# The 16 heads' score sums and the spreading of the attention as full 128x128 products

## The edit

A new tile `head_of_all` holds `head_of` eight times, side by side, made once by a copy on GpSimd. With it as the stationary operand the head sums come out on all 128 partitions, each head's row eight times. The minimum, the exponential, its sum, the reciprocal and the scaling are done on 128 partitions instead of 16. The spreading has a 128x128 stationary operand in place of a 16x128 one; its moving operand is the first 16 columns of the full identity, which picks the first 16 rows.

```diff
-        low = sb("low", [H, 1])
-        prob = sb("prob", [H, H])
-        row_sum, inv_sum = sb("row_sum", [H, 1]), sb("inv_sum", [H, 1])
-        spread = sb("spread", [H, GROUP, H])
+        head_of_all = sb("head_of_all", [P, GROUP, H])
+        low = sb("low", [P, 1])
+        prob = sb("prob", [P, H])
+        row_sum, inv_sum = sb("row_sum", [P, 1]), sb("inv_sum", [P, 1])
+        spread = sb("spread", [P, GROUP, H])
...
             def sum_scores(b):
+                if b == 0:
+                    pe.wait_ge(*heads_set.at(0))
                 pe.wait_ge(*score_part_made.at(b))
-                pe.matmul(d_high[0:H, 0, 0:H], head_of, score_part[:, :], start=True, stop=True).then_inc(score_done.sem, 1)
+                pe.matmul(d_high[:, 0, 0:H], head_of_all[:, :, :], score_part[:, :], start=True, stop=True).then_inc(score_done.sem, 1)
...
                 pe.wait_ge(*spread_made.at(b))
-                pe.matmul(d_high[:, 0, 0:H], spread[:, :, :], ident[0:H, 0:H], start=True, stop=True).then_inc(spread_done.sem, 1)
+                pe.matmul(d_high[:, 0, 0:H], spread[:, :, :], ident[:, 0:H], start=True, stop=True).then_inc(spread_done.sem, 1)
...
                 act.wait_ge(*low_made.at(b))
-                act.activation(prob[:, :], d_high[0:H, 0, 0:H], ACT.Exp, scale=-1.0, bias=low[:, 0:1],
+                act.activation(prob[:, :], d_high[:, 0, 0:H], ACT.Exp, scale=-1.0, bias=low[:, 0:1],
                                accum_out=row_sum[:, 0:1]).then_inc(prob_made.sem, 1)
...
-                dve.tensor_reduce(low[:, :], d_high[0:H, 0, 0:H], AX.X, ALU.min).then_inc(low_made.sem, 1)
+                dve.tensor_reduce(low[:, :], d_high[:, 0, 0:H], AX.X, ALU.min).then_inc(low_made.sem, 1)
...
-                dve.tensor_scalar(spread[:, :, :], prob[:, :].unsqueeze(1).to_broadcast([H, GROUP, H]), inv_sum[:, 0:1], None,
+                dve.tensor_scalar(spread[:, :, :], prob[:, :].unsqueeze(1).to_broadcast([P, GROUP, H]), inv_sum[:, 0:1], None,
                                   ALU.mult).then_inc(spread_made.sem, 1)
...
+            def set_heads():
+
+                pool.wait_ge(constants_in.sem, 16)
+                pool.tensor_copy(head_of_all[:, :, :], head_of.unsqueeze(1).to_broadcast([P, GROUP, H])).then_inc(heads_set.sem, 1)
...
-            root("1", 0); split_low(pool, "fk"); root("1", 1); split_low(pool, "fv"); mix_low(pool, 0, "r")
+            root("1", 0); split_low(pool, "fk"); root("1", 1); split_low(pool, "fv"); set_heads(); mix_low(pool, 0, "r")
```

More of the change, by code:

```diff
@@ L189, in macaron @@
         g_done, masked_made = signal("g_done"), signal("masked_made")
+        heads_set = signal("heads_set")
         score_part_made, score_done = signal("score_part_made"), signal("score_done")
@@ L633, in _ @@
             act.wait_ge(halves_set.sem, 1)
-            act.activation(row_sum[:, :], minus_half[0:H, 0:1], ACT.Tanh)
+            act.activation(row_sum[:, :], minus_half[:, 0:1], ACT.Tanh)
             act.wait_ge(mu_in_done.sem, 16)
```

## The program it belongs to

```python
x = x + 0.5 * ffn(layernorm(x), W_r, W_k, W_v, mu_r, mu_k)
x = x + attn(layernorm(x), Wq, Wk, Wv, Wo, bo)
x = x + 0.5 * ffn(layernorm(x), W_r, W_k, W_v, mu_r, mu_k)

# attn: the 16 heads attend to each other, the tokens are spread over 16 channels a head
q, k, v = (swapaxes((x @ W).reshape(N, S, 16, 16), 1, 2) for W in (Wq, Wk, Wv))
energy = einsum('nahd,nbhd->nab', ...)       # summed over tokens and channels: 16x16 a sequence
attention = softmax(energy / sqrt(16), axis=2)
out = einsum('nab,nbsd->nasd', attention, v).reshape(N, S, 256) @ Wo + bo
```

## Where the time went without the edit

| what | value |
|---|---|
| time, median of 3 runs | 153.06 us (152.77 to 153.08) |
| the profiled execution: its time | 153.67 us |
| the profiled execution: span of the slowest core | 152.1 us (cores from 148.2 to 152.1) |
| TensorE (PE) busy | 143.4 us, 94% of the span |
| VectorE (DVE) busy | 120.6 us, 79% |
| ScalarE (ACT) busy | 101.0 us, 66% |
| GpSimd (POOL) busy | 66.0 us, 43% |
| share of TensorE in the chain that ended last | 86% |
| mean granted TensorE clock of the slowest core | 0.989 of full speed |

### Profiler output for the unedited kernel

One profiled execution on the slowest core, in us unless ns is written; L12 is line 12 of the kernel. 1 busy time (PEld: TensorE's weight loads), 2 busy tenths in 40 slices (PEclk: granted clock), 3 DMA queues, 4 the chain that ended last, 5 costly groups with the idle time before them and its releaser, 6 DMA issues.

```text
span 152.1 us, 3618 instructions; the slowest of 8 cores (148.2 to 152.1 us)
## 1 busy us (share of the span) xinstructions
PE 143.4 (94%) x1038; PEld 133.7 (88%) x1038; DVE 120.6 (79%) x276; ACT 101.0 (66%) x173; POOL 66.0 (43%) x60
## 2 busy tenths in 40 slices
PE   6967999999999999989999999999999999999990
PEld 6966979799978999978999988999979999989990
DVE  0068899998995788996988979789777699978674
ACT  3016999999894997205993166695576977799520
POOL 1042567583665760883209637900054604700040
PEclk9996999999999999999999999999999999999999
DMA  3999700000000000000000000000000000007015
GB/s 66 210 283 293 239 23 2 0 0 4 0 0 2 4 2 0 2 4 0 0 0 4 0 2 4 0 0 0 4 2 0 0 6 0 0 8 263 9 69 207
DMA packets 5825, 6.52 MB, mean 43 GB/s; under 512 B 560, under 2 KB 4912, under 8 KB 5808
## 3 DMA queue, kind: packets, MB, share of 16 engines
q1 hardware_dynamic: 5248, 5.90, 12.5%
q10 hardware_dynamic: 560, 0.40, 1.2%
HBM read 4.20 MB, written 2.10 MB: 41 GB/s over the span
## 4 chain that ended last, share of the span: by engine, by line
PE 86%; DMA 4%; DVE 4%; issue 2%; POOL 1%; ACT 1%; DVEq 0%; ACTq 0%; POOLq 0%
PE ps_c L328 12%; PE ps_a L328 11%; PE ps_d L342 8%; PE ps_d L398 7%; PE ps_c L336 6%; PE ps_a L336 6%; PE ps_c L313 5%; DMA res<-in_x 4%; PE ps_b L305 4%; PE ps_b L328 4%; PE ps_b L313 3%; PE ps_a L305 3%; PE ps_a L462 3%; PE ps_b L336 3%; PE ps_c L319 2%
## 5 line engine op out<-in xcount | busy, mean ns | idle before, releaser
L678 DVE BATCH_NORM_STATS2 stats<-res 128x6 f32<-128x256 f32 x32 | 11.4, 412 | 6.4 <-DMA res<-in_x 6.2
L272 POOL TENSOR_TENSOR res<-res,gate 128x512 f32<-128x512 f32 x5 | 7.1, 1418 | 21.0 <-DVE gate L724 21.0
L847 POOL TENSOR_SCALAR neg_mean<-mean_var 128x4 f32<-128x4 f32 x8 | 1.8, 228 | 30.4 <-DVE mean_var L684 30.4
L524 ACT ACTIVATE z_f<-res,shift,rstd 128x256 f32<-128x256 f32 x22 | 11.8, 601 | 1.7 <-POOL shift L853 1.7
L485 PE MATMUL ps_d<-blank 128*128 128x128 f32 x74 | 11.4, 327 | 1.4 <-POOL blank L855 1.4
L485 PEld LDWEIGHTS ps_d<-blank 128*128 128x128 f32 x74 | 11.2, 244 | 1.4 <-issue 1.4
L234 POOL TENSOR_TENSOR mix0r_l<-mix0r,mix0r_h 128x1024 fp32r<-128x1024 f32 x4 | 10.0, 2505 | 4.1 <-ACT mix0r_h L560 4.1
L398 PE MATMUL ps_d<-z_a 128*128 128x256 f32 (+1 forms) x64 | 11.2, 328 | 0.1
L398 PEld LDWEIGHTS ps_d<-z_a 128*128 128x128 f32 x64 | 10.0, 191 | 1.3 <-issue 0.5
L241 DVE TENSOR_TENSOR act_l<-act_k,act_h 128x1024 fp32r<-128x1024 f32 x8 | 9.7, 1216 | 1.3 <-ACT act_k L578 1.3
L264 POOL TENSOR_TENSOR res<-res,bo_all 128x1024 f32<-128x1024 f32 x4 | 9.5, 2385 | 2.8 <-ACT z_a L524 2.7
(11 more groups left out here) (218 smaller groups left out, 508.6 us busy)
## 6 DMA issues: line engine op xcount, KB each, us to landing
res<-in_x SPq DMA_DIRECT2D x7, 256.0 KB, 8.1
out<-res SPq DMA_DIRECT2D x7, 256.0 KB, 2.7
res<-in_x ACTq DMA_DIRECT2D x1, 256.0 KB, 6.8
w_fk<-in_f_wk SPq DMA_DIRECT2D x1, 256.0 KB, 7.0
w_fr<-in_f_wr SPq DMA_DIRECT2D x1, 256.0 KB, 9.5
w_fv<-in_f_wv SPq DMA_DIRECT2D x1, 256.0 KB, 7.1
w_k<-in_wk SPq DMA_DIRECT2D x1, 256.0 KB, 6.8
wq_d<-in_wq SPq DMA_DIRECT2D x1, 256.0 KB, 8.3
```

The lines of the kernel that those rows point to most:

```text
L272: eng.tensor_tensor(stream, stream, gate[q % 2][:, part, :], ALU.add).then_inc(added[ADD_BY[2 * q + h]].sem, 1)
L524: act.activation(z[:, t, :], res[b][:, t, :], ACT.Identity, scale=rstd[n, b][:, t:t + 1], bias=shift[n, b][:, t:t + 1]).then_inc(made.sem, 1)
L678: dve.bn_stats(stats_of[n, b][:, t, :], res[b][:, t, :]).then_inc(stat[n].sem, 1)
```

## Forecast, written ahead of the run

TensorE, busy 94%, was taken as the bound: 0.11 us saved on the head sum plus 0.31 on the spreading, 0.42 per sequence, 1.7 over four, two thirds kept (1.1), giving 151.95 us; 151.1 to 152.9 eight times in ten.

## On the chip

Run time went down by 0.58%.

The changed kernel takes 152.00 us (median of 5 runs, 151.54 to 152.72) where the kernel before takes 153.06 us (152.77 to 153.37): ratio 0.9942, 95% interval 0.9922 to 0.9962, a gain of 0.6%. Of every kernel the fast runs alone are compared; one slow run, of 174.95 us, of the kernel with the full spreading alone is left out.

The account below looks back on a forecast made before the run.

Parts of the forecast that it names:

- TensorE as the bound: Whole kernel: TensorE busy 94% of the span, 86% of the chain that ended last, changed products on it for all four sequences.
- The price of a full product: Head sum and spreading on TensorE: with full operands two passes take 0.22 us, saving 0.11 and 0.31 us per sequence.
- The surplus: Passes behind head sum and spreading, third sequence: 0.19 and 0.21 us extra, read as leaving the full array and coming back.
- The rival: Both products: surplus stays, head sum dearer by 0.08 us, spreading cheaper by 0.10 at most, 153.0 us; within 0.2%: 0.15.
- the rival's dearer head sum: Head sum on TensorE: if the surplus stays, its larger load makes it dearer by 0.08 us.
- The copy on GpSimd: New copy, 128 elements per partition, expected to fit before an instruction ahead of which GpSimd idled 1.17 us.
- The share that reaches the end: Whole kernel: two thirds of 1.7 us saved, 1.1 us, kept; the rest lost where TensorE waits for VectorE or ScalarE.

## Looking back

### Why the prediction was right, and which step of it was incomplete

The main cause of the 1.06 us gained is that TensorE no longer goes over to a narrow stationary operand and back. The spreading of the attention as a 16x128 product cost 0.53 us of TensorE's time per sequence, of which 0.31 us was for the two changes of shape; as a full 128x128 product it costs 0.23. Given the full spreading alone, the kernel took 152.15 us against 153.17 for the kernel before on the same chip. The head sum (128x16 before) fell from 0.33 to 0.22 us; given that alone, with the softmax on 128 partitions, the kernel took 152.87 us.

**TensorE as the bound: right, but for the first sequence.** The prediction had the changed products on the chain that ended last, and the softmax unchanged in duration. VectorE and ScalarE did the same softmax on eight times the partitions in nearly the same time (the minimum 175 ns for 158, the reciprocal 153 for 140, the exponential 275 for 267), and the spreading alone, made full with the softmax left on 16 partitions, gave 0.77 us of the 1.11 us gained from the first head sum to the end. In the first sequence the products were on that chain and their price was not what set its length, as said below.

**The price of a full product: right.** The prediction put it at two passes of 0.11 us, by the passes of other full products; 0.22 and 0.23 us were measured in place, and 0.22 us when a full product was added to each sequence.

**The surplus read as the cost of leaving and re-entering the full array: right.** Issuing the narrow spreading a second time in the kernel before added 0.22 us at the third sequence and 0.75 us in all, no more than a full product adds: only the edges are dear. In the trace of the kernel before, the narrow weight load began 0.21 us behind the last full matmul's start and the next full load 0.32 us behind the narrow one's; in the changed kernel both begin under a running matmul, ahead of their own. The Trainium skill says in "TensorEngine Tiling (Array Packing)", Key Properties, that "Changing tiling mode (not just tile) drains the TensorE"; the trace agrees, with that 0.21 us at the way in, as far as a 16x128 operand is such a change of mode, which no record here names. The Trainium skill also says in "TensorE: Matmul & The Clock Gate", LDWEIGHTS (loading the stationary operand), that a load's time goes by its columns and not by its rows. The trace agrees in that the 16x128 load took 182 ns and the 128x128 load 190, while the 128x16 load took 94; an eighth of the columns took half the time, not an eighth. This fits the head sum, which had less to give: its own two passes took 0.14 us before, against 0.32 for the spreading's, while the surplus behind was much the same, 0.19 and 0.21.

**The rival, that the surplus belongs to the short 16-column pass and stays: wrong.** The moving operand has 16 columns before and after, and the cost of the spreading fell by 0.30 us. A surplus of 0.1 us does stay behind the full product, but it is part of the 0.22 us that any full product of two passes costs here. In one place the rival's dearer head sum was real: in the second sequence, where the sum waits for VectorE, its two full loads could not be pulled ahead, and it took 0.37 us in place of 0.20; only because 0.14 us of idle time behind it went as well did nothing come of it.

**The copy on GpSimd: right.** It took 0.29 us, in a stretch where GpSimd waited anyway; 0.93 us of idle time was left behind it.

**The share that reaches the end: right in size, partly by luck, and incomplete in place.** The prediction expected 1.7 us of savings on TensorE, let two thirds of it through, 1.1 us, and named the wait before the second head sum as a place of loss. The two thirds had no working behind them. Measured from the first head sum to the end, 1.11 us came through (medians over the cores): nothing in the first sequence, 0.21 us in the second, 0.55 in the third and 0.43 from the fourth on, where 0.42 each was the full saving. The wait for VectorE did take the second head sum's 0.11 us. The larger loss was the first sequence's whole 0.4 us, which the prediction did not see: 21.40 us lay between the first and the second head sum both before and after, and a further full product put there in the changed kernel left them at 21.40.

What sets that stretch is, by the traces, how fast TensorE's sequencer passes its waits. Behind the first spreading stand eight transposes, each with a wait of its own, and four waits more. From the moment the softmax lets the sequencer go to the last of these waits it took 1.71 us before and 1.71 us after, though everything but one PSUM buffer was ready when its wait came up; the array, with less to do, was idle in between. The relu that frees the buffer, made 0.43 us shorter, gave back 0.12 us in the changed kernel and 0.05 in the kernel before. That the other waits are the rest was not tried in a kernel with fewer of them.

### What to carry to other kernels

A small product among large ones costs TensorE more by the shape of its stationary operand than by its work: when the engine is the bound and is not held up just ahead of the product, fill it up with repeated columns or zero rows to 128x128, and price the result as two ordinary passes, 0.11 us each here. Behind a wait for another engine the larger loads stand open: there the full head sum brought nothing. And look at how many waits follow: behind the first spreading twelve of them stood with only eight passes in between, and nothing saved on the array there reached the end. Read the cost from the passes behind it too, since 0.2 us of the 0.53 stood there and not in the product's own row. When several narrow products of one shape can stand side by side, only the first one pays: the second narrow spreading cost 0.22 us, as a full one does.

### What was not expected of the hardware

Waits that had long been satisfied were not free: TensorE's sequencer, with one transpose behind each, passed them 0.11 to 0.13 us apart, where the array alone takes such a pass in 0.11.

Zero rows and wider operands were as good as free: the 16-partition softmax with a zero-filled operand gained as much on the spreading (0.24 us left) as the one that computes each head eight times (0.23). And the cost of narrow operands was not symmetric: 0.31 us for a pair of changes to and from 16x128, but only 0.11 us more than a full product for 128x16.
